# Attention: another order of VectorE's and ScalarE's work within a block of queries

### What does this kernel compute?

```python
k_nope = (nkv @ w_dk_nope).reshape(b, s, h, d_nope).transpose(0, 2, 1, 3)
v = (nkv @ w_dv).reshape(b, s, h, d_v).transpose(0, 2, 1, 3)
v = v * (1.0 / jnp.sqrt(jnp.float32(h * d_v)))
...
scores = jnp.einsum('bhqd,bhkd->bhqk', q, k) * attn_scale
scores = jnp.where(causal[None, None], scores, -jnp.inf)
probs = jax.nn.softmax(scores, axis=-1)
out = jnp.einsum('bhqk,bhkd->bhqd', probs, v)
```

### What was edited?

On VectorE the low parts of the projections and of the turned blocks move ahead of the denominator, and the low part of the probabilities of block `u - 1` moves to the end of the block. On ScalarE the exponentials of a block are cut in two calls, with the first projection's cast between them; blocks `i < 4` have only two exponentials, and both stand ahead of the cast as before.

```diff
                 row_max(u)
-                if u:
-                    p_low(u - 1)
-                denom(u)
                 for item in kv_items(h, i):
                     kv_low(item)
+                if u >= 2:
+                    t_evict(u - 2)
+                denom(u)
                 for ph, g, half in pv_steps(h, i):
                     if half:
                         o_low(ph, g)
-                if u >= 2:
-                    t_evict(u - 2)
+                if u:
+                    p_low(u - 1)
...
-        def exps(u):
+        def exps(u, c0, c1):
...
-            for ch in range(CH[u], CH[u + 1]):
+            for ch in range(CH[u] + c0, CH[u] + c1):
...
-                exps(8 * h + i)
-                for item in kv_items(h, i):
+                exps(8 * h + i, 0, 2)
+                for item in kv_items(h, i)[:1]:
+                    kv_high(item)
+                if i >= 4:
+                    exps(8 * h + i, 2, 4)
+                for item in kv_items(h, i)[1:]:
                     kv_high(item)
```

### Where does the old version spend its time?

The page is one execution under the profiler, slowest core; times in us unless marked ns, Lnnn a source line. Parts: engine busy times, 40 slices in busy tenths (PEclk is TensorE's granted clock), DMA queues, the critical chain, the costliest instruction groups (busy, mean ns, idle before and its releaser), DMA issues.

```text
span 4128.4 us, 71379 instructions; the slowest of 8 cores (4117.7 to 4128.4 us)
## 1 busy us (share of the span) xinstructions
PE 3914.8 (95%) x27348; PEld 2454.9 (59%) x27348; DVE 1828.7 (44%) x3189; ACT 948.9 (23%) x1780; POOL 1176.3 (28%) x984
## 2 busy tenths in 40 slices
PE   7889999997999999989999999998989898989999
PEld 5775444444666666656666666566566656564444
DVE  4431026633444444434444444365655565663221
ACT  5331112211111111121111111244444444432000
POOL 2103345431111111111111111144544454554221
PEclk8999999998999999999999999999999999999999
DMA  5213336543444444465444444601111111124762
GB/s 168 71 45 75 77 83 173 118 112 66 82 82 82 82 82 82 82 159 100 81 82 82 82 82 82 169 24 35 30 35 29 35 29 35 29 51 117 194 153 82
DMA packets 134955, 346.81 MB, mean 84 GB/s; under 512 B 16480, under 2 KB 37216, under 8 KB 132448
## 3 DMA queue, kind: packets, MB, share of 16 engines
q0 software_dynamic: 72064, 196.12, 25.5%
q1 hardware_dynamic: 62560, 146.13, 11.7%
HBM read 454.38 MB, written 50.33 MB: 122 GB/s over the span
## 4 chain that ended last, share of the span: by engine, by line
PE 87%; issue 3%; DMA 3%; DVE 2%; POOL 2%; ACT 2%; SPq 0%; DVEq 0%; ACTq 0%; POOLq 0%
PE pb L873 10%; PE pb L874 10%; PE pb L838 9%; PE pb L839 9%; PE pb L724 9%; PE pb L726 9%; PE pb L725 9%; PE pb L933 3%; PE pb L977 2%; PE pb L978 2%; PE pb L979 2%; POOL heap L673 2%; PE pb L950 2%; PE pb L951 2%; PE pb L952 2%
## 5 line engine op out<-in xcount | busy, mean ns | idle before, releaser
L724 PE MATMUL pb<-heap 128*128 128x512 bf16 (+2 forms) x2880 | 817.9, 302 | 5.9 <-DVE heap L1129 2.3
L838 PE MATMUL pb<-heap 128*128 128x256 f16 x3584 | 790.5, 273 | 29.6 <-DVE heap L1215 13.3
L725 PE MATMUL pb<-heap 128*128 128x512 bf16 (+2 forms) x2880 | 817.4, 301 | 0.0
L726 PE MATMUL pb<-heap 128*128 128x512 bf16 (+2 forms) x2880 | 816.7, 301 | 0.0
L839 PE MATMUL pb<-heap 128*128 128x256 f16 x3584 | 790.4, 273 | 0.0
L873 PE MATMUL pb<-heap 128*128 128x512 f16 x2048 | 777.9, 380 | 7.3 <-DVE heap L1243 7.3
L874 PE MATMUL pb<-heap 128*128 128x512 f16 x2048 | 777.9, 380 | 0.0
L673 POOL TENSOR_SCALAR heap<-heap 128x256 bf16<-128x256 f32 (+7 forms) x128 | 406.9, 3179 | 560.4 <-PE pb L933 470.1
L1246 DVE TENSOR_TENSOR heap<-heap,pb 128x512 f32<-128x512 f32 x480 | 324.7, 686 | 362.8 <-PE pb L874 362.8
L633 POOL TENSOR_TENSOR heap<-heap 128x1024 f16<-128x1024 f32 x64 | 135.7, 2120 | 1113.2 <-ACT heap L1506 1113.2
L838 PEld LDWEIGHTS pb<-heap 128*128 128x128 f16 x3584 | 351.9, 98 | 79.2 <-issue 31.0
(11 more groups left out here) (136 smaller groups left out, 4771.5 us busy)
## 6 DMA issues: line engine op xcount, KB each, us to landing
heap<-w POOLq DMA_DIRECT2D x256, 512.0 KB, 9.3
heap<-wdq SPq DMA_DIRECT2D x48, 384.0 KB, 3.7
heap<-wpr SPq DMA_DIRECT2D x64, 256.0 KB, 3.4
heap<-xall SPq DMA_DIRECT2D x15, 1024.0 KB, 5.9
heap<-wcq SPq DMA_DIRECT2D x24, 512.0 KB, 4.7
heap<-xall SPq DMA_DIRECT2D x36, 256.0 KB, 9.5
heap<-wdq POOLq DMA_DIRECT2D x48, 192.0 KB, 4.6
qD<-heap POOLq DMA_DIRECT2D x32, 256.0 KB, 4.8
```

The costliest lines, as they stand in the source:

```text
L724: e.matmul(o, wh, xh, start=first, stop=False)
L725: e.matmul(o, wh, xl, start=False, stop=False)
L726: return e.matmul(o, wl, xh, start=False, stop=last)
L838: e.matmul(pp(i), w1_t(p, sl, j), tv(v, 0, j), start=(j == 0), stop=False)
```

### How long did it take before?

| what | value |
|---|---|
| time, median of 3 (lowest to highest) | 4518.15 us (4126.5 to 4652.52) |
| the profiled execution's own time | 4130.02 us |
| its span on the slowest core | 4128.4 us |
| TensorE busy | 3914.8 us (95%) |
| VectorE busy | 1828.7 us (44%) |
| GpSimd busy | 1176.3 us (28%) |
| ScalarE busy | 948.9 us (23%) |
| TensorE's share of the chain that ended last | 87% |
| TensorE busy in a stretch of attention, 3200 to 3400 us | 183.18 of 200 us, granted clock 0.98 |

### What was predicted before the run?

TensorE was taken to bound the attention stage, with only its waits to be won. 36 us won less 8 us handed back gave 28 us off 4130: 4102 us, between 4080 and 4130 us 8 times in 10.

### Faster or slower?

Run time went up by 1.1%.

The change makes the kernel slower. Set against the kernel before, its time is 1.0107 of it (95% interval 1.0086 to 1.0127): about 4171 us against about 4127, some 44 us. The profiled execution took 4175.89 us, against 4130.02. Only executions in which the cores of both dies held about the same clock are compared.

What follows compares the result with a forecast made beforehand.

Steps and rivals of the forecast that it cites:

- Where TensorE loses time in attention: TensorE bounds attention and loses time ahead of the turned blocks (L933), most of it, 54.1 us, waiting for v (L1268).
- 36 us won on the v projections: VectorE in attention subtracts the second v projection about 2.4 us earlier, over some 15 heads: 36 us won.
- The waits for the low part of k and for ScalarE's evictions stay: TensorE's attention waits of 16.1 us for k (L1266) and 22.2 us for evictions (L1549) were to remain unchanged.
- The low part of the probabilities, now ahead of the row maxima, gives back 0.5 us a head, 8 us in all: VectorE's low part, up to 2.35 us, makes later exponentials hand back 0.5 us a head, some 8 us.
- The strongest way to the other side, 4150 us: Widest block's low part fully delays row maxima: 38 us lost against 36 won, plus smaller delays; no separate chance given.

### Why was the prediction wrong?

The forecast was 4102 us with a range of 4080 to 4130, a small gain; measured were about 4171 us, a loss of 1.1%. The main cause of the loss is a collision between two engines. VectorE's low part of the probabilities (L1296), moved to the end of the block, starts 0.3 us behind GpSimd's high part of the next block (L673). In the widest case, once a head, the 1792-wide low part then takes 5.29 us instead of 2.22, 16 times in all, right ahead of the row maxima for which the next block's exponentials wait. With one wait added that keeps the two operations apart, and nothing else touched, the kernel took 4098.25 us, 0.9923 of the kernel before. With the low part started 0.3 us ahead of the high part instead, it took 4100.93 us.

Point by point:

- **Where TensorE loses time in attention.** It was said that it loses it ahead of the turned blocks (the probabilities that it transposes, L933), to VectorE's low part of the v projections (L1268) above all, 54.1 us. That held: with the two operations kept apart this wait is 20.3 us, and TensorE's idle time ahead of the turned blocks is 66.5 us instead of 93.8.
- **36 us won on the v projections.** The forecast let VectorE subtract them about 2.4 us earlier in some 15 heads. The mechanism was right and the size nearly, once nothing collides: 54.1 less 20.3 is 34 us. In the changed kernel itself only 8 us of it arrived (54.1 to 45.9), because the row maxima, the exponentials and the casts that feed the subtraction all came late.
- **The waits for the low part of k and for ScalarE's evictions stay.** Right where nothing collides (16.1 before and 16.6 us then, 23.0 and 23.6); in the changed kernel the one for k grew to 22.2.
- **The low part of the probabilities, now ahead of the row maxima, gives back 0.5 us a head, 8 us in all.** This is the step that failed. It priced the operation at what it took before, at most 2.35 us for the widest block. In its old place the low part stood ahead of the denominator, which releases GpSimd's next high part, and so it never ran beside a high part. In its new place it runs beside GpSimd's longest operation. Once a head it takes 5.29 us, TensorE waits 25.4 us for low parts that it never waited for, and most of the gain on v does not arrive: idle time ahead of the turned blocks rose by 23 us where a net 28 us was to be won. With the two kept apart it fell by 27 us, so that about 7 of the 34 us were handed back. The 8 us fit a kernel without the collision.
- **The strongest way to the other side, 4150 us.** It let the low part delay the row maxima by its full length, once a head. It named the right operation and the right path, but took the length as 2.4 us, 38 us in all, and most of its 20 us of loss stood on smaller delays without a number of their own. With 5.3 us in place of 2.4 its sum comes to about 4197 us, above the measured time: it had the direction, not the cause.
- **The clock was left out.** In attention (2700 to 3700 us) the granted clock was 0.98 before, 0.96 after, and 1.00 with the two kept apart; TensorE's busy time for the same work was 3914.8, 3942.0 and 3904.0 us. The loss is thus more than the added waits of 23 us, and the gain of the kernel with the wait, 32 us, more than the 27 us of waits that it saves. The clock came back when the collision went, but why it fell was not tested by itself.

The trace of the kernel before held a sign of this. There the 1536-wide low part took 2.72 us, longer than the 1792-wide one with 2.22. In one head it starts 0.12 us behind two subtractions for the weights on GpSimd (L273):

```profile
3126.75 3.78 POOL L273 TENSOR_TENSOR heap<-heap 128x512 bf16<-128x512 f32 x2
3126.87 2.65 DVE L1296 SCALAR_TENSOR_TENSOR heap<-heap 128x1536 bf16<-128x1536 f32 x1
```

In the changed kernel, where it no longer meets them, it takes 1.82 us. A narrower operation that takes longer than a wider one of the same line was asking what ran beside it.

The Trainium skill, on the page SBUF — State Buffer, section Who interferes with whom, says that a VectorE instruction with two SBUF inputs contends with a GpSimd instruction that reads SBUF, and that the order of issue decides which of them blocks. The low part is such an instruction (probabilities and their high part), and the high part reads SBUF. The traces agree on who pays: with VectorE 0.29 us ahead GpSimd took 7.10 us instead of 5.44, with VectorE 0.32 us behind VectorE took 5.27 instead of 2.08. The same page of the Trainium skill, section Summary: rules for kernel authors, also says that the one that comes second blocks fully until the first has ended. With GpSimd second the trace is close to that: it ended 5.31 us after VectorE's end, with 5.44 us of its own to do. With VectorE second it is not: its 5.27 us ended 0.15 us after GpSimd's recorded end, where a full block would have put 2.08 us between the two. The recorded spans of GpSimd are rough, so what is firm is VectorE's own time: a GpSimd operation of 5.44 us added 3.19 us to it, 0.32 us after its start. The measurement decides.

### What carries over to other kernels?

Before an operation is moved, look not only at what it waits for and who waits for it, but at what runs on the other engines in its new place. An operation put right behind the signal that starts another engine's long one runs beside that one every time; here VectorE and GpSimd both worked on operands in SBUF, and a wait that kept them apart made the kernel 76 us faster than without it. If the two must overlap, let the one on the critical path start first: swapping two neighbours in VectorE's list was worth 75 us here.

### What did the runs show of the hardware?

- In the overlaps of VectorE's low part and GpSimd's high part read here, the one that started second paid, and the first took its usual time. In the changed kernel a 256-wide high part, 0.92 us elsewhere, took 2.86 us on GpSimd when it started at 3166.24 us, 0.28 us behind a 2048-wide low part that ran to 3168.31. The low part took 2.35 us, as it does in the kernel before where it had waited for GpSimd.
- VectorE, starting second, did not stand until GpSimd's recorded end. In the changed kernel the 768-wide low part, starting 0.32 us behind a high part that ran its usual 2.84 us, took 1.60 us instead of 1.01 and ended 0.92 us ahead of GpSimd's recorded end:

```profile
3118.74 1.60 DVE L1296 SCALAR_TENSOR_TENSOR heap<-heap 128x768 bf16<-128x768 f32 x1
```

```profile
3118.42 2.84 POOL L673 TENSOR_SCALAR heap<-heap 128x1024 bf16<-128x1024 f32 x1 [4.86 <-DVE heap L1291]
```

- The granted clock in attention (2700 to 3700 us) was lower in the kernels in which TensorE idled more ahead of the turned blocks: 0.96 with 117.2 us of idle time (the changed kernel), 0.98 with 102.9 (the low part back behind the row maxima) and with 93.8 (before), and 1.00 with 71.1 (the low part started ahead of the high part) and with 66.5 (the wait added). What sets it was not tested by itself.
